# A streamed matrix product: the last unit's tiles split into a whole-row half and a half in ranges of blocks

### What is the reference?

```python
w = einsum('bf,of->bo', wfts, ft_w) + ft_b      # (1024, 4)
b = einsum('bf,of->bo', bfts, ft_w) + ft_b
acc = stm * concatenate([w, b], 1) + (1 - stm) * concatenate([b, w], 1)
l1_x = clip(acc, 0, 1)
l2_x = clip(einsum('bi,oi->bo', l1_x, l1_w) + l1_b, 0, 1)
y = einsum('bi,oi->bo', l2_x, l2_w) + l2_b
```

### What was edited?

The last unit's tiles 0 to 3 now come over all 80 blocks: three as one piece each, the fourth in two pieces of 40 blocks. TensorE multiplies these four tiles on their own; ScalarE copies their sums out of PSUM, GpSimd multiplies them by the mixing weights, and TensorE adds their groups before the last step. Tiles 4 to 7 come in the ranges of 40, 20, 10 and 10 blocks, one tile a piece. The unit has 21 pieces in place of 11, and 160 block multiplications of 128 columns in place of 100 of 256, 128 and 64 columns. The last product and the last group sums cover the second half of the columns alone.

```diff
-PIECES = ([(0, 40, t, 2) for t in (0, 2, 4, 6)] + [(40, 20, t, 4) for t in (0, 4)]
-          + [(60, 10, t, 4) for t in (0, 4)] + [(70, 10, 0, 4), (70, 10, 4, 2), (70, 10, 6, 2)])
-
-STEPS = ((4, 0, 40, 0, TILES), (6, 40, 20, 0, TILES), (8, 60, 10, 0, TILES),
-         (9, 70, 10, 0, 4), (10, 70, 10, 4, 2), (11, 70, 10, 6, 2))
-ADD_W = 2
+
+HALF_T = TILES // 2
+RANGES = ((0, 40), (40, 20), (60, 10), (70, 10))
+PIECES = ([(0, 80, t) for t in range(HALF_T - 1)] + [(0, 40, HALF_T - 1), (40, 40, HALF_T - 1)]
+          + [(first, blocks, t) for first, blocks in RANGES for t in range(HALF_T, TILES)])
+
+STEPS = ((HALF_T, 0, 40, 0, HALF_T), (HALF_T + 1, 40, 40, 0, HALF_T),
+         *((HALF_T + 1 + (i + 1) * HALF_T, first, blocks, HALF_T, HALF_T) for i, (first, blocks) in enumerate(RANGES)))
+FIRST_DONE, ADD_W, ADD_FIRST = 1, 3, 5
...
-            for i, (first, blocks, tile, tiles) in enumerate(PIECES):
-                sp.dma_start(raw[1][:, tile:tile + tiles, first * Q:(first + blocks) * Q],
-                             feats[1][:, tile:tile + tiles, HALF_F + first * Q:HALF_F + (first + blocks) * Q]
+            for i, (first, blocks, tile) in enumerate(PIECES):
+                sp.dma_start(raw[1][:, tile, first * Q:(first + blocks) * Q],
+                             feats[1][:, tile, HALF_F + first * Q:HALF_F + (first + blocks) * Q]
                              ).then_inc(tail_loaded[i], 16)
...
+            pool.wait_ge(first_copied, 1)
+            nc.gpsimd.tensor_tensor(mixed[1][:, 0:N // 2], b_sums[:], mix[1][:, 0:N // 2],
+                                    ALU.mult).then_inc(first_mixed, 1)
...
+            act.wait_ge(first_summed, 1)
+            nc.scalar.copy(b_sums[:], acc[1][:, 0:N // 2]).then_inc(first_copied, 1)
...
-            def turn(side, first, blocks, tile, tiles=1):
-                part = raw[side][:, tile:tile + tiles, first * Q:(first + blocks) * Q]
-                part = part.rearrange("p t (b f) -> p t b f", f=Q)
+            def turn(side, first, blocks, tile):
+                part = raw[side][:, tile, first * Q:(first + blocks) * Q]
                 return nc.vector.transpose(part, part)
...
-            nc.vector.tensor_tensor(mixed[1][:], acc[1][:, 0:N], mix[1][:], ALU.mult).then_inc(b_mixed, 1)
+            nc.vector.tensor_tensor(mixed[1][:, N // 2:N], acc[1][:, N // 2:N], mix[1][:, N // 2:N],
+                                    ALU.mult).then_inc(b_mixed, 1)
...
-            def add_groups(side):
+            def add_groups(side, start, count, stop=False):
                 by_group = mixed[side][:].rearrange("p (a g r) -> p g a r", g=GROUPS, r=Q)
                 for g in range(GROUPS):
-                    last = nc.tensor.matmul(p_x1[g * Q:(g + 1) * Q, 0:GN], cols[:, C_SEL:C_SEL + Q],
-                                            by_group[:, g], start=side == 0, stop=side == SIDES - 1)
+                    last = nc.tensor.matmul(p_x1[g * Q:(g + 1) * Q, start * Q:(start + count) * Q],
+                                            cols[:, C_SEL:C_SEL + Q], by_group[:, g, start:start + count],
+                                            start=side == 0, stop=stop)
                 return last
 
             for i, (pieces, *part) in enumerate(STEPS):
                 if i == ADD_W:
                     pe.wait_ge(w_mixed, 1)
                     pe.wait_ge(cols_in, 16)
-                    add_groups(0)
+                    add_groups(0, 0, 2)
+                if i == ADD_FIRST:
+                    pe.wait_ge(first_mixed, 1)
+                    add_groups(1, 0, 1)
+                if i == FIRST_DONE + 1:
+
+                    pe.wait_ge(first_copied, 1)
                 pe.wait_ge(tail_turned, pieces)
-                last = multiply(UNITS - 1, *part, last=i == len(STEPS) - 1)
+                last = multiply(UNITS - 1, *part, last=i in (FIRST_DONE, len(STEPS) - 1), after=i > FIRST_DONE)
+                if i == FIRST_DONE:
+                    last.then_inc(first_summed, 1)
             last.then_inc(b_summed, 1)
             pe.wait_ge(b_mixed, 1)
-            add_groups(1).then_inc(x1_sum, 1)
+            add_groups(1, 1, 1, stop=True).then_inc(x1_sum, 1)
```

More of the change, by code:

```diff
@@ L91, in evaluate @@
         w_sums = sb("w_sums", [P, N])
+        b_sums = sb("b_sums", [P, N // 2])
         x1 = sb("x1", [P, GN])
@@ L121, in evaluate @@
         w_mixed = sem("w_mixed")
+        first_summed = sem("first_summed")
+        first_copied = sem("first_copied")
+        first_mixed = sem("first_mixed")
         b_summed = sem("b_summed")
@@ L240, in _, with multiply @@
             nc.tensor.matmul(p_x2[:, 0:GN], rows[0:1, R_L1B:R_L1B + P], one_row[:, 0:GN], start=True, stop=False)
-            def multiply(unit, first, blocks, tile=0, tiles=TILES, last=False):
+            def multiply(unit, first, blocks, tile=0, tiles=TILES, last=False, after=False):
                 side, half = unit % SIDES, unit // SIDES
@@ L249, in multiply @@
                         raw[side][:, tile:tile + tiles, b * Q:(b + 1) * Q],
-                        start=False, stop=last and b >= first + blocks - NQ)
+                        start=False, stop=last and b >= first + blocks - NQ, skip_group_check=after)
                 return done
```

### What does the profiler show before the change?

How to read it: one execution, slowest core, us unless ns; L and a number is a source line. 1 busy time by engine, 2 the same in 40 slices (tenths; PEclk the granted TensorE clock), 3 DMA queues, 4 the chain that set the end, 5 groups by cost and what they waited for, 6 DMA issues and landing times.

```text
span 112.4 us, 1558 instructions
## 1 busy us (share of the span) xinstructions
PE 49.3 (44%) x710; PEld 27.1 (24%) x710; DVE 93.0 (83%) x47; ACT 12.1 (11%) x10; POOL 5.5 (5%) x7
## 2 busy tenths in 40 slices
PE   0048000000059994000099990000199961998851
PEld 0036000000035561000045540000045520444530
DVE  0023999999999997799999999999898888989941
ACT  0009999000000000000000000000000010000000
POOL 8900000000000000000000000000000011000000
PEclk9999999999999999955556999655559999599999
DMA  3999999999999999999999999999999999999100
GB/s 77 392 381 423 423 434 426 412 426 430 423 423 430 419 414 426 430 423 423 426 419 423 417 434 423 423 430 401 413 417 410 408 396 397 378 362 346 45 0 1
DMA packets 7989, 42.16 MB, mean 375 GB/s; under 512 B 776, under 2 KB 2824, under 8 KB 4912
## 3 DMA queue, kind: packets, MB, share of 16 engines
q1 hardware_dynamic: 7984, 42.08, 92.2%
HBM read 42.08 MB, written 0.00 MB: 374 GB/s over the span
## 4 chain that ended last, share of the span: by engine, by line
DMA 50%; SPq 26%; PE 11%; DVE 9%; issue 2%
DMA raw<-bfts 50%; SPq L144 17%; PE acc L246 10%; DVE raw L204 8%; SPq L152 8%; DVE mixed L220 0%; PE p_x L279 0%; SPq L147 0%; PE p_x L263 0%; SPq L149 0%; SPq L148 0%; PE p_y L283 0%; DVE y_out L227 0%; DVE x L225 0%; DVE x L223 0%
## 5 line engine op out<-in xcount | busy, mean ns | idle before, releaser
L204 DVE STREAM_TRANSPOSE raw<-raw 128x2560 f32<-128x2560 f32 (+2 forms) x38 | 89.9, 2407 | 6.2 <-DMA raw<-bfts 4.3
L246 PE MATMUL acc<-raw,w_diag 128*32 128x256 f32 (+2 forms) x680 | 44.5, 424 | 52.5 <-DVE raw L204 52.5
L246 PEld LDWEIGHTS acc<-raw,w_diag 128*32 128x32 f32 x680 | 23.4, 125 | 73.4 <-DVE raw L204 33.9
L176 ACT COPY w_diag<-w_cols 32x640 f32<-32x640 f32 x8 | 10.4, 1350 | 0.1
L179 ACT COPY w_sums<-acc 128x256 f32<-128x256 f32 x1 | 0.4, 373 | 71.9 <-PE acc L246 71.9
L184 DVE STREAM_TRANSPOSE w_cols<-w_rows 32x640 f32<-32x640 f32 x1 | 0.8, 831 | 7.2 <-DMA w_rows<-ft_w 7.2
L235 PE MATMUL acc<-one_row,rows 1*128 1x256 f32 x4 | 2.0, 662 | 7.2 <-DMA rows<-param_rows 7.2
L167 POOL TENSOR_TENSOR mixed<-w_sums,mix 128x256 f32<-128x256 f32 x1 | 0.7, 728 | 87.1 <-ACT w_sums L179 87.1
L163 POOL MEMSET w_diag<- 128x5120 f32 x1 | 4.4, 4360 | 0.0
L235 PEld LDWEIGHTS acc<-one_row,rows 1*128 1x128 f32 x4 | 1.2, 319 | 7.3 <-issue 7.2
L187 DVE TENSOR_SCALAR mix<-p_stm,cols 128x256 f32<-128x256 f32 x1 | 0.5, 484 | 2.1 <-PE p_stm L236 2.1
(11 more groups left out here) (14 smaller groups left out, 3.6 us busy)
## 6 DMA issues: line engine op xcount, KB each, us to landing
raw<-wfts SPq DMA_DIRECT2D x16, 1280.0 KB, 19.1
raw<-bfts SPq DMA_DIRECT2D x14, 1280.0 KB, 27.3
raw<-bfts SPq DMA_DIRECT2D x3, 640.0 KB, 13.4
raw<-bfts SPq DMA_DIRECT2D x2, 320.0 KB, 9.3
w_rows<-ft_w SPq DMA_DIRECT2D x1, 80.0 KB, 6.0
cols<-param_cols SPq DMA_DIRECT2D x1, 26.0 KB, 5.3
rows<-param_rows SPq DMA_DIRECT2D x1, 24.2 KB
out<-y_out SPq DMA_DIRECT2D x1, 4.0 KB, 1.4
```

The costliest lines, as they stand in the source:

```text
L176: nc.scalar.copy(diag[:, :, :, s], w_cols[:].rearrange("p b o c -> p c b o")).then_inc(w_ready, 1)
L204: return nc.vector.transpose(part, part)
L246: done = nc.tensor.matmul(acc[side][j * Q:(j + 1) * Q, tile * Q:(tile + tiles) * Q], w_diag[:, half * HALF_B + b].rearrange("p q s o -> p ...
```

### How long did it take before?

| | |
|---|---|
| time, median of 3 runs | 114.26 us (114.09 to 114.26) |
| profiled execution's own time | 114.22 us |
| its span in the trace | 112.4 us |
| VectorE busy | 93.0 us (83%) |
| TensorE busy | 49.3 us (44%) |
| bytes read | 42.08 MB, mean 374 GB/s over the span |
| chain that ended last | DMA 50%, SyncE's queue 26%, PE 11%, DVE 9% |

### What was expected?

The prediction took the transfer stream to set the pace, its last pieces passing through transpose, multiplication and mixing. Terms 0.9 + 0.8 - 0.1 + 0.2 = 1.8 us, taken as 1.5, gave 112.8 us, range 112.1 to 114.0.

### Faster or slower?

The edit saved 0.71% of the run time.

The changed kernel takes 113.46 us (median of 6 runs, 113.26 to 113.85) where the kernel before takes 114.25 us: a ratio of 0.9929, interval 0.9914 to 0.9944. The time lies inside the range and 0.66 us above the likeliest value. The profiled execution took 113.26 us with a span of 111.2 us, against 114.22 and 112.4 before, so the traces compare one execution each and show 1.0 to 1.2 us where the medians show 0.8. The changed kernel's traced execution is the shortest of its six.

What follows compares the result with a forecast made beforehand.

Steps and rivals of the forecast that it cites:

- two terms on the stream: Last unit's transfers: longer rows save 0.9 us on the path, and smaller last pieces save 0.8 us in landing and transposing.
- Longer rows end the stream 0.9 us sooner, and that is on the path: Last unit's 10.5 MB of transfers: about 25.7 us in place of 26.6, less gain if ten more transfers cost something.
- A transfer takes 1.8 us to land, and smaller last pieces save 0.8 us behind the stream: VectorE's last transposes: landing plus pieces of 320 elements leave about 2.3 us behind the stream in place of 3.1.
- The last ten blocks, 128 columns wide, take 0.65 us, 0.1 more: TensorE's last ten blocks: 128 columns wide in place of 64, about 0.65 us in place of 0.53, 0.1 us lost.
- Product and group sums give back 0.2 us: Kernel's end: product (0.42 us) and group sums (0.32 us) are halved in width, giving back about 0.2 us.
- TensorE at half clock for all 80 of the second half's blocks could make it slower, 115.3 us: TensorE after idling: 1.2 GHz, 118 ns a block, ends near 109.2 us, not 107.96; kernel 115.3 us; slower 0.11.

### Why was the prediction right on the time and wrong on the cause?

The main cause of the gain is that the last unit's pieces became smaller, from the fourth on. VectorE has to transpose every element, and it can begin a piece only when the whole of it has landed. Before, it waited for each large piece until 98.90 us and then had 8.48 us of transposes left. After, its last wait ends at 88.78 us and 17.26 us of transposes follow without a gap, to 106.04 in place of 107.39 us. Of its waits for the last unit (2.1 us before, 0.7 after), 1.23 us were before the fourth to sixth pieces and are gone; the first three pieces kept their size, came in rows of 10240 in place of 5120 bytes, and their waits fell by 0.20 us. Cutting the kernel before's pieces to one tile each, with its short rows and its joint multiplication, gave 113.34 us (ratio 0.9916, interval 0.9898 to 0.9934). Putting pieces of two and four tiles back into the changed kernel's second half gave 114.53 us (1.0020, 1.0003 to 1.0038), with everything else as changed.

The forecast, 1.5 us of gain, was built on the stream. The median gain is 0.8 us, about half of it, and that the time still lies in the range is partly luck: what VectorE no longer waited came near to what two terms on the stream had been made to give.

- **Longer rows end the stream 0.9 us sooner, and that is on the path.** Half wrong. No bytes moved past 105.0 us, where before they moved until just short of 105.5, and the last unit's rates rose. But the end didn't follow the stream's end: the run with one-tile pieces and short rows kept the old stream and had the whole gain, and the run with the second half in larger pieces had the new stream's end and none of it. Row length counts elsewhere. With the changed kernel's pieces fetched in rows of 5120 to 1280 bytes throughout, the gain went (114.14 us, 0.9969 to 1.0002): the three whole tiles, which VectorE waits for one by one, cost it 1.61 us of waiting in place of 0.7, in a traced execution that was 0.6 us longer than the median. So the whole-tile pieces need long rows; what the long rows gave against the kernel before, whose first pieces came in rows of 5120 bytes, this run doesn't show. It also had 32 transfers in place of 21; the run with one-tile pieces had 32 as well and lost nothing by it.
- **A transfer takes 1.8 us to land, and smaller last pieces save 0.8 us behind the stream.** Wrong in its mechanism. (Its own terms, 1.8 us of landing and 0.36 of transposing, make 2.2 us and not the 2.3 it used, so 0.9 saved.) The 1.8 us came from counting bytes back from an end at 104.3 us that was read off slices of 2.81 us. Windows show a tail instead: from 104 to 105 us the stream still moved 105 GB/s with 0.29 of the DMA engines' time. Counted back over the windows the sixth piece's bytes are still through near 97.0 us, so the 1.8 us may stand as an estimate. But VectorE ran without a wait from 98.90 us on, so neither the landing nor the size of the very last piece set its end; the 7680 elements it had left did.
- **The last ten blocks, 128 columns wide, take 0.65 us, 0.1 more.** Mis-sized: 0.85 us in place of 0.53, so 0.32 us lost. The kernel before had ten blocks of that width itself, and its trace has them busy for 0.8 us (count, us busy, mean ns, idle before):

```profile
L246 PE MATMUL acc<-raw,w_diag 128*32 128x128 f32 x20 | 0.8, 278 | 0.0
```

Of the sum of 1.8 us that was forecast the traces show 1.2: 0.2 are missing here, and 0.35 at the transposes, which end 1.35 us sooner where the two terms above had made 1.7.
- **Product and group sums give back 0.2 us.** Right: from the end of the last block to the end of VectorE's last operation it is 0.18 us less.
- **TensorE at half clock for all 80 of the second half's blocks could make it slower, 115.3 us.** The granted clock did fall, to 0.50 from 102 to 104 us, and the second half's first 40 blocks took 4.03 us; from 104 us on it was 0.96 and more. TensorE was then busy up to the last ten blocks, which began at 106.09 us, level with VectorE's end at 106.04. With TensorE kept busy between the halves, those 40 blocks took 2.65 us and the last ten waited 0.66 us for VectorE, yet began at 106.13 us, and the time was 113.78 us (0.9931 to 0.9983). So the low clock took TensorE's slack and delayed nothing. What the rival had right is that multiplications must be moved ahead: with the same transfers and all eight tiles multiplied together the kernel took 117.53 us.

What the early mixing of the first half is worth by itself was not tried. The changed kernel's six runs spread from 113.26 to 113.85 us, more than the kernel before's beside them (114.09 to 114.37); why stays open.

The chain of waits before gave DMA 50% and VectorE 9%, which reads as a bound by transfers. It was one only up to VectorE's last wait. The Trainium skill's page "DMA: Bandwidth & Descriptors" (Rules for kernel authors) asks for at least 1 MiB a transfer for the most bandwidth. In this case the stream moved 363 GB/s from 98 to 100 us in pieces of one tile (160 to 640 KB) and 365 in pieces of up to four (320 to 1280 KB), with rows of the same lengths, and the smaller ones made the kernel faster. The Trainium skill's page "Perfetto Trace Analysis" (DMA Optimizations) says that splitting may end the task sooner if "DMA engines are generally idle". Here they were busy throughout (DMA share 1.02 from 80 to 90 us in the run with one-tile pieces) and splitting still helped, because the consumer waited for whole pieces.

### What carries over to other kernels?

At the end of a stream, find the consumer's last wait for a transfer and the work it has left from there: their sum is the end, and bytes that land sooner after that wait change nothing. Make pieces small enough that this wait comes early, but no smaller than that; once the consumer meets the stream, finer pieces only move its wait. Before a kernel is rebuilt around a new order, try the cheap part alone: here smaller pieces in the old order gave all of the gain (113.34 us against 113.46), and the new order made the separate half necessary (117.53 us without it).

### What did the runs show of the hardware that was not expected?

- Small pieces cost VectorE little. With the changed kernel's tiles 0 to 2 also in two pieces of 40 blocks, transposes of 1280 elements began 1.39 us apart (88.08, 89.47), and in the changed kernel the last ones, of 320, began at 104.78, 105.18 and 105.57: 1.09 and 1.23 ns an element.
- The stream doesn't stop at once. In the kernel before the rate fell from 319 GB/s (103 to 104 us) to 105 and 44 and ended near 105.5 us.
- TensorE's clock did not follow the length of the idle stretch alone. In the changed kernel it fell from 1.00 to 0.50 after 2.29 us without multiplications, while it had already begun the second half at 1.00. With the second half in pieces of two and four tiles, 3.60 us of idling came before the same 40 blocks, and they ran at 1.00, in 2.39 us. What decides it is not shown.

```profile
97.90:100.10 2.20, 0.00 (x0) 0.00 (x1) 2.20 (x3) 0.24 (x1) 0.46 (x1) 1.00 1.04 389
100.10:102.00 1.90, 1.87 (x45) 1.90 (x49) 1.90 (x3) 0.00 (x0) 0.00 (x0) 0.65 1.06 366
102.00:104.00 2.00, 2.00 (x48) 2.00 (x42) 2.00 (x6) 0.00 (x0) 0.00 (x0) 0.50 0.71 245
```

```profile
101.20:103.70 2.50, 2.43 (x88) 2.37 (x88) 2.10 (x1) 0.00 (x0) 0.00 (x0) 1.00 0.86 295
```

These are windows of the changed kernel, then of the one with the second half in pieces of two and four tiles, with the granted clock third from the end: 1.00 is 2.4 GHz and 0.50 is 1.2 GHz. The Trainium skill's page "TensorE: Matmul & The Clock Gate" (What's actually happening) lists these two states; the rows agree, with 0.65 for a stretch that holds some of each.
